# Bias by matmul, kernel rounding on two engines, and a shorter distance to the second pass in a conv and quantised dense kernel

## The chip, the cores and the metric

One core of a Trainium2 chip runs the whole kernel. The metric is the device time of one execution in microseconds (us). Five engines work side by side, each on its own list of instructions in order: PE (TensorE, matmuls and weight loads), DVE (VectorE), ACT (ScalarE), POOL (GpSimd) and SP (SyncE, which here only issues DMAs). They meet at semaphores: an instruction adds to one when it ends, and another engine waits for a count.

## The reference

`x` is 64 x 64 x 1024 (f32). A grouped convolution with 9 taps, a context term and a bias give the input of a dense layer of 1024 to 1024 whose input, weights, bias and output are all fake-quantised; its result is added to `x`.

```python
def _L0_cond_ref(x, c, weight, c_weight, bias):
    out = lax.conv_general_dilated(x, weight, window_strides=(1,), padding=[(4, 4)],
        dimension_numbers=('NCH', 'OIH', 'NCH'), feature_group_count=4)
    ctx = jnp.einsum('nd,od->no', c, c_weight)
    return out + ctx[:, :, None] + bias[None, :, None]

def _fake_quant(x, bits, axis):
    bound = float(2 ** (bits - 1) - 1)
    absmax = jnp.max(jnp.abs(x), axis=axis, keepdims=True)
    scale = absmax / bound
    return jnp.round(jnp.clip(x / scale, -bound, bound)) * scale

def _L0_ffn_ref(x, kernel, bias):
    xq = _fake_quant(x, bits=8, axis=-1)
    kq = _fake_quant(kernel, bits=8, axis=0)
    y = jnp.einsum('bsd,df->bsf', xq, kq)
    y = y + _fake_quant(bias, bits=16, axis=-1)[None, None, :]
    return _fake_quant(y, bits=8, axis=-1)

x = x + _L0_ffn_ref(_L0_cond_ref(x, ...), L0_ffn_kernel, L0_ffn_bias)
```

## The kernel before

The 4096 rows are cut into 32 tiles of 128 rows (8 samples by 16 channels of one group). A tile t goes through these stages, and each engine's list of them is written out by hand: a prologue, then a loop over steps k.

- SP loads the tile's windows (`xwin`, `load_xwin`, L174) and later its rows of x (`o_sb`, `load_x`, L191).
- ACT rounds the windows to a coarser f32 (`round_x`, x_hi, L296). POOL computes the rest, `x_lo = xwin - x_hi` (`split`, L233 to L241).
- PE convolves: `conv_start` (a context term from `ctx2`, L439, then x_hi with w_hi) and `conv_rest` (x_hi with w_lo, then x_lo with w_hi, all L425). The results of even and odd tiles lie in two halves of `conv_ps`.
- DVE takes the column maximum (`column_max`, L643), PE spreads it over the partitions (`spread_max`, L457), DVE makes the scales and the rounded levels a_int (`levels`, L661 to L673).
- PE transposes the levels into `turn_ps` (`turn_levels`, L468) and ACT takes them from there into `a_t` (`take_levels`, L326).
- PE multiplies with the quantised kernel kq in two halves of 512 columns, `dense(t, 0)` and `dense(t, 1)` (L482). Half 0 runs LAG = 2 steps behind the conv. Half 1, the second pass, runs `second_step(t)` = t + LATE less the number of `CATCH_UP` marks that t has reached, so before it is 5 steps behind first and 2 at the end. A step in which two tiles have their second pass is a catch-up step.
- DVE scales a half (`scale_half`, L629) and adds the bias to half 0 (`add_bias`, L638); POOL adds it to half 1 (L246). DVE takes the row maximum (`out_scale`, L696), ACT rounds to levels and back (`quantise`, L345 and L348), POOL adds x (`add_x`, L254), SP stores.

The dense kernel is prepared in the prologue, in eight blocks of 128 outputs. SP loads them in pairs (`load_k`). DVE's `k_levels(pair)` takes maxima, scales and inverses (L596 to L603), and rounds itself the blocks in `DVE_K` (L608), each of which adds one to the semaphore `k_rounded_dve`. ACT rounds those in `ACT_K` (`k_round`, L301). PE's `k_turn(user)` transposes a block into PSUM, and ACT's `k_take(user)` copies it into kq (L310). The ten users are `K_USERS = (0, 1, "scale0", 2, 3, 4, 5, 6, 7, "scale1")`: user 5 is block 4, user 9 is the second half of the output scales (L495, L308). Users from 5 on share one PSUM bank, and each of them waits for the take of the one before.

The bias is loaded into all 128 partitions by one DMA (`b_row`), DVE takes its scale (`bias_scale`, L614 to L620), and ACT makes its levels (`bias_levels`, L316 and L319).

The lists around the change, for DVE: k_levels(0), k_levels(1), column_max(0), bias_scale, levels(0), column_max(1), levels(1), column_max(2), scale_half(0,0), levels(2), add_bias(0,0), column_max(3), k_levels(2), scale_half(1,0), ... For PE, behind conv 2: turn(1), dense(0,0), conv 3, turn(2), dense(1,0), conv 4, k_turn(5), turn(3), k_turn(6), dense(2,0), conv 5, and so on, with each spread inside the next conv. In `split` POOL has one wait for the rounding of the kernel:

```python
def split(t):
    wait(pool, "hi_made", t + 1)
    wait(pool, "k_rounded_dve", 2 if t == 1 else 0)
    wait(pool, "conv_made", t - XSPLIT + 1)
```

## Time and profile before

| | us |
|---|---|
| median of 3 runs | 274.17 (273.69 to 274.66) |
| profiled execution | 273.69 |
| its span on the core | 272.0 |
| PE busy, share of the span | 251.7 (93%) |
| DVE busy | 222.0 (82%) |
| POOL busy | 193.9 (71%) |
| ACT busy | 159.9 (59%) |

All positions below are in us from the span's start. A row of the timeline has start, length, engine, line, operation, output and inputs, and the number of instructions that it merges; in brackets stands the idle time before it and what released it. The ends of matmuls are modelled and overlap with the next start, so PE is best read by its starts. PEld are the weight loads of PE. DMA queues and HBM are busy at most two thirds of the time behind the first 30 us.

### The profile page before, as it was taken

What the parts mean: (1) busy time and instruction counts of PE and PEld (TensorE: products, weight loads), DVE (VectorE), ACT (ScalarE), POOL (GpSimd) and SP (SyncE); (2) the same over time, 40 slices, a digit from 0 to 9 for tenths busy, and PEclk for the clock granted to TensorE, in tenths of its full rate; (3) what the DMA queues carried; (4) which work ended last, traced back from release to release, by engine and by line L of the source; (5) the groups of instructions that cost most, each with busy time, mean ns of one, the idle gap of its engine ahead of it and who ended that gap; (6) DMA issues with size and microseconds to landing.
All of it is one profiled execution on the core that took longest, in us unless ns stands there. A gap on an engine that the chain in (4) does not pass through costs nothing.

```text
span 272.0 us, 4081 instructions
## 1 busy us (share of the span) xinstructions
PE 251.7 (93%) x1350; PEld 163.3 (60%) x1372; DVE 222.0 (82%) x447; ACT 159.9 (59%) x170; POOL 193.9 (71%) x104
## 2 busy tenths in 40 slices
PE   7989999999999999999999999999999999999800
PEld 3576666666666666666656666656666666665400
DVE  1697799567888888888898889988899887888674
ACT  5386778325555655556575459655595557765651
POOL 2537333445888888859899798978889888844973
PEclk9999999999999999999999999999999999999985
DMA  7997962140456565666548466675556664444454
GB/s 237 407 397 283 303 239 96 65 155 2 147 202 203 216 205 199 227 232 198 203 186 269 163 225 232 239 278 158 199 204 244 232 232 157 154 155 157 155 210 176
DMA packets 15799, 56.04 MB, mean 206 GB/s; under 512 B 1954, under 2 KB 1954, under 8 KB 15778
## 3 DMA queue, kind: packets, MB, share of 16 engines
q1 hardware_dynamic: 15488, 55.71, 58.1%
q8 instruction: 11, 0.18, 0.2%
q14 instruction: 10, 0.08, 0.1%
q10 hardware_dynamic: 290, 0.07, 0.1%
HBM read 38.99 MB, written 16.78 MB: 205 GB/s over the span
## 4 chain that ended last, share of the span: by engine, by line
POOL 51%; issue 39%; DVE 4%; DMA 3%; SPq 0%; POOLq 0%; ACT 0%; DVEq 0%
POOL x_lo L238 27%; POOL y L246 15%; POOL o_sb L254 10%; DMA k_raw<-ffn_kernel 3%; DVE k_max L596 2%; DVE o_sb L705 1%; DVE y_max L696 0%; SPq L179 0%; DVE k_int L608 0%; DVE dense_ps L629 0%; ACT y_int L356 0%; DVE y L638 0%; DVE last_max L713 0%; DVEq L41 0%; POOLq L131 0%
## 5 line engine op out<-in xcount | busy, mean ns | idle before, releaser
L482 PE MATMUL dense_ps<-kq,a_t 128*128 128x512 bf16 x474 | 112.8, 379 | 1.9 <-ACT k_scale_b L308 0.6
L238 POOL TENSOR_TENSOR x_lo<-xwin,x_hi 128x1032 fp32r<-128x1032 f32 x32 | 76.7, 2398 | 43.1 <-ACT x_hi L296 36.7
L254 POOL TENSOR_TENSOR o_sb<-y,o_sb 128x1024 f32<-128x1024 f32 x31 | 73.7, 2381 | 24.7 <-ACT y L348 24.7
L482 PEld LDWEIGHTS dense_ps<-kq,a_t 128*128 128x128 bf16 x496 | 47.5, 101 | 46.2 <-issue 1.1
L326 ACT CAST a_t<-turn_ps 128x1024 bf16<-128x1024 int16 x32 | 32.4, 1012 | 63.3 <-PE turn_ps L468 63.3
L643 DVE TENSOR_REDUCE small_ps<-conv_ps 128x8 f32<-128x1024 f32 x32 | 39.4, 1230 | 22.6 <-PE conv_ps L425 22.6
L345 ACT ACTIVATE y_int<-y,y_inv 128x1024 int16<-128x1024 f32 x31 | 35.6, 1148 | 28.3 <-DVE y_inv L687 28.3
L246 POOL TENSOR_TENSOR y<-y,bq 128x512 f32<-128x512 f32 x33 | 41.8, 1272 | 1.0 <-DVE y L629 1.0
L696 DVE TENSOR_REDUCE y_max<-y 128x1 f32<-128x1024 f32 x31 | 37.5, 1210 | 2.2 <-POOL y L246 2.0
L673 DVE TENSOR_TENSOR a_int<-conv_ps,inv 128x1024 int16<-128x1024 f32 (+1 forms) x32 | 37.0, 1157 | 0.0
L348 ACT ACTIVATE y<-y_int,y_scale 128x1024 f32<-128x1024 int16 x31 | 35.7, 1152 | 1.0
L425 PE MATMUL conv_ps<-x_hi,w_lo 128*128 128x512 f32 x128 | 35.8, 401 | 0.0
L425 PE MATMUL conv_ps<-x_hi,w_hi 128*128 128x512 f32 x128 | 35.4, 398 | 0.0
L425 PE MATMUL conv_ps<-x_lo,w_hi 128*128 128x512 f32 x128 | 35.2, 397 | 0.0
L296 ACT CAST x_hi<-xwin 128x1032 fp32r<-128x1032 f32 x32 | 33.8, 1056 | 0.8 <-DMA xwin<-x_windows 0.8
L425 PEld LDWEIGHTS conv_ps<-x_lo,w_hi 128*128 128x128 f32 x128 | 24.1, 188 | 6.1
L425 PEld LDWEIGHTS conv_ps<-x_hi,w_hi 128*128 128x128 f32 x128 | 24.3, 190 | 4.7
L425 PEld LDWEIGHTS conv_ps<-x_hi,w_lo 128*128 128x128 f32 x128 | 23.8, 189 | 5.6
L439 PE MATMUL conv_ps<-select,ctx 128*128 128x512 f32 x64 | 25.7, 485 | 0.2 <-ACT x_hi L296 0.2
L629 DVE SCALAR_TENSOR_TENSOR dense_ps<-dense_ps,row_scale,k_scale_b 128x512 f32<-128x512 f32 x31 | 23.0, 743 | 3.0 <-PE dense_ps L482 2.9
L629 DVE SCALAR_TENSOR_TENSOR y<-dense_ps,row_scale,k_scale_b 128x512 f32<-128x512 f32 x31 | 23.0, 742 | 2.3 <-PE dense_ps L482 2.3
L638 DVE TENSOR_TENSOR y<-dense_ps,bq 128x512 f32<-128x512 f32 x31 | 21.1, 680 | 0.1
(65 smaller groups left out, 189.6 us busy)
## 6 DMA issues: line engine op xcount, KB each, us to landing
xwin<-x_windows SPq DMA_DIRECT2D x32, 516.0 KB, 4.5
o_sb<-x_rows SPq DMA_DIRECT2D x32, 512.0 KB, 4.6
out<-o_sb SPq DMA_DIRECT2D x31, 512.0 KB, 2.9
k_raw<-ffn_kernel SPq DMA_DIRECT2D x4, 1024.0 KB, 12.1
w_raw<-taps SPq DMA_DIRECT2D x2, 256.0 KB, 3.1
b_row<-ffn_bias SPq DMA_DIRECT2D x1, 512.0 KB, 12.1
...
```

Of the source, the lines that this page charges most:

```text
L238: pool.tensor_tensor(x_lo[:, at].rearrange("p n b -> p (n b)"), xwin[:, t % XWIN, :], x_hi[:, at].bitcast(F32).rearrange("p n b -> p (n b) ...
L246: pool.tensor_tensor(y[:, t % YRING, half(h)], y[:, t % YRING, half(h)], bq[:, half(h)], ALU.add).then_inc(s["biased1" if h else "biased0_ ...
L254: pool.tensor_tensor(o_sb[:, at, :], y[:, t % YRING, :], o_sb[:, at, :], ALU.add).then_inc(s["o_made"], 1)
L296: act.copy(x_hi[:, t % XSPLIT].rearrange("p n b -> p (n b)"), xwin[:, t % XWIN, :]).then_inc(s["hi_made"], 1)
L345: act.activation(y_int[:, t % 2], y[:, t % YRING, :], ACT.Copy, scale=y_inv[:, t % 2:t % 2 + 1]).then_inc(s["y_rounded"], 1)
L348: act.activation(y[:, t % YRING, :], y_int[:, t % 2], ACT.Copy, scale=y_scale[:, t % 2:t % 2 + 1]).then_inc(s["y_dequantised"], 1)
L425: mm = pe.matmul(conv_ps[:, at, hs, :].rearrange("p (n b) -> p n b", n=NH), w[:, ch, g].rearrange("p q o -> p (q o)"), x[:, x_at, hs * NH: ...
L482: mm = pe.matmul(dense_bank(t, h), a_t[:, t % LEVELS, q].rearrange("b j o -> b (j o)"), kq[:, q, half(h)], start=(q == 0), stop=(q == Q - 1))
L629: dve.scalar_tensor_tensor(out=to, in0=dense_bank(t, h), scalar=row_scale[:, t % RSRING:t % RSRING + 1], in1=k_scale_b[:, half(h)], op0=AL ...
L643: dve.tensor_reduce(cmax_ps, conv_ps[:, t % 2].rearrange("p h (n b) -> p (h n) b", b=BLOCKS), AX_X, ALU.max, apply_absolute_value=True).th ...
L673: dve.tensor_tensor(a_int[:, at, 0:mine * BLOCKS] .rearrange("p (n b) -> p n b", b=BLOCKS), conv_cols(at)[:, 0:mine, :], inv8[:, at, 0:min ...
L696: dve.tensor_reduce(y_max[:, at], y[:, t % YRING, :], AX_X, ALU.max, apply_absolute_value=True).then_inc(s["y_max_made"], 1)
```

## The change

The edits are these:

1. The bias comes as one row of one partition, by a DMA on ACT's queue, the first there. PE spreads it over the partitions by two matmuls with a row of ones, into the banks of `dense_ps`, between the first warm-up and the context's matmuls. DVE's bias_scale reads it from there and stands ahead of the context's copies; ACT's bias_levels stands behind round_x(0). `k_turn(0)` waits until the levels are read.
2. SP loads the third and fourth pair of kernel blocks earlier: k 2 ahead of window 2, k 3 ahead of window 3.
3. `DVE_K` is (2, 3, 4, 6), `ACT_K` (0, 1, 5, 7). `split(3)` waits for the third rounding of DVE and `split(4)` for the fourth.
4. `k_levels(2)` and `k_levels(3)` stand earlier on DVE, k_turns 3 to 9 earlier on PE, and ACT's rounds and takes with them. The loop starts one step earlier.
5. `LATE` is 4 and `CATCH_UP` (10, 16): the second pass runs 4 steps behind, later 3, and 2 from tile 16 on. `YRING` is 5, and x is loaded 2 steps behind instead of 3.

The diff, cut to its core:

```diff
-LAG, LATE, CATCH_UP = 2, 5, (10, 15, 20)
-XWIN, XSPLIT, LEVELS, YRING, ORING, RSRING = 4, 3, 6, 6, 6, 8
+LAG, LATE, CATCH_UP = 2, 4, (10, 16)
+XWIN, XSPLIT, LEVELS, YRING, ORING, RSRING = 4, 3, 6, 5, 6, 8
...
-ACT_K = (0, 1, 4, 5, 6, 7)
-DVE_K = (2, 3)
+ACT_K = (0, 1, 5, 7)
+DVE_K = (2, 3, 4, 6)
...
-        b_row = sb("b_row", [P, F], F32)
+        b_row = sb("b_row", [1, F], F32)
...
+        bias_ps = dense_ps[:].rearrange("p h f -> p (h f)")
...
             load_k(1)
             load_xwin(1)
+            load_k(2)
             load_xwin(2)
-            sp.dma_start(b_row[:], bias.partition_broadcast(P)).then_inc(s["b_in"], 16)
+            load_k(3)
             load_xwin(3)
-            load_k(2)
-            load_k(3)
...
-                wait(pool, "k_rounded_dve", 2 if t == 1 else 0)
+                wait(pool, "k_rounded_dve", {1: 2, 3: 3, 4: 4}.get(t, 0))
...
+            act.dma_start(b_row[:], bias.unsqueeze(0)).then_inc(s["b_in"], 16)
             act.dma_start(condt[:], cond_t).then_inc(s["cond_in"], 16)
...
             warm_up()
+            pe.wait_ge(s["b_in"], 16)
+            for h in range(2):
+                pe.matmul(dense_ps[:, h, :], ones[0:1, :], b_row[:, half(h)], start=True, stop=True
+                          ).then_inc(s["b_spread"], 1)
             pe.wait_ge(s["cond_made"], 1)
...
                 wait(pe, "k_taken", user if user >= 5 else (0, 0, 0, 1, 2)[user])
+                if user == 0:
+                    pe.wait_ge(s["b_rounded"], 1)
...
             conv_start(1)
+            k_turns(3, 4)
             spread_max(0)
-            k_turns(3, 4)
             conv_rest(1)
```

Three places in the lists. The first is POOL's splits of tiles 0 to 7, the subtraction that makes x_lo, with their waits. Before:

```order
L238 TENSOR_TENSOR x_lo<-xwin,x_hi 128x1032 [waits hi_made]
L238 TENSOR_TENSOR x_lo<-xwin,x_hi 128x1032 [waits k_rounded_dve,hi_made]
L238 TENSOR_TENSOR x_lo<-xwin,x_hi 128x1032 [waits hi_made]
L238 TENSOR_TENSOR x_lo<-xwin,x_hi 128x1032 [waits conv_made,hi_made] x5
L246 TENSOR_TENSOR y<-y,bq 128x512 [waits b_made,scaled1]
```

The same place now:

```order
L238 TENSOR_TENSOR x_lo<-xwin,x_hi 128x1032 [waits hi_made]
L238 TENSOR_TENSOR x_lo<-xwin,x_hi 128x1032 [waits k_rounded_dve,hi_made]
L238 TENSOR_TENSOR x_lo<-xwin,x_hi 128x1032 [waits hi_made]
L238 TENSOR_TENSOR x_lo<-xwin,x_hi 128x1032 [waits conv_made,k_rounded_dve,hi_made] x2
L238 TENSOR_TENSOR x_lo<-xwin,x_hi 128x1032 [waits conv_made,hi_made] x2
L246 TENSOR_TENSOR y<-y,bq 128x512 [waits b_made,scaled1]
```

The splits of tiles 3 and 4 have a wait for DVE's rounding that they did not have, and the first bias addition stands one split earlier.

The second is DVE behind column_max(2). Before, from the scaling of dense(0,0) to the kernel's third pair:

```order
L629 SCALAR_TENSOR_TENSOR dense_ps<-dense_ps,row_scale,k_scale_b 128x512
L661 TENSOR_REDUCE small_ps<-small_ps 128x8
L664 RECIPROCAL inv8<-small_ps 128x8
L666 ISA picked,row_scale<-small_ps,mask 128x8
L666 ISA row_scale 128x1
L673 TENSOR_TENSOR a_int<-conv_ps,inv8 128x1024
L638 TENSOR_TENSOR y<-dense_ps,bq 128x512
L643 TENSOR_REDUCE small_ps<-conv_ps 128x8
L651 SCALAR_TENSOR_TENSOR col_max<-small_ps,mask_q 128x64
L596 TENSOR_REDUCE k_max<-k_raw 128x2
L600 TENSOR_SCALAR k_scale<-k_max 128x1 x2
L603 RECIPROCAL k_inv<-k_scale 128x2
```

Now:

```order
L630 SCALAR_TENSOR_TENSOR dense_ps<-dense_ps,row_scale,k_scale_b 128x512
L607 TENSOR_REDUCE k_max<-k_raw 128x2
L611 TENSOR_SCALAR k_scale<-k_max 128x1 x2
L614 RECIPROCAL k_inv<-k_scale 128x2
L619 TENSOR_SCALAR k_int<-k_raw,k_inv 128x1024
L662 TENSOR_REDUCE small_ps<-small_ps 128x8
L665 RECIPROCAL inv8<-small_ps 128x8
L667 ISA picked,row_scale<-small_ps,mask 128x8
L667 ISA row_scale 128x1
L674 TENSOR_TENSOR a_int<-conv_ps,inv8 128x1024
L639 TENSOR_TENSOR y<-dense_ps,bq 128x512
```

The third pair stands right behind the scaling of dense(0,0), ahead of levels(2), and DVE's rounding of block 4 (L619) is part of it.

The third is PE, from conv 4's last part (x_lo with w_hi) to dense(0,1). Before, with conv 5 in it:

```order
L425 MATMUL conv_ps<-x_lo,w_hi 128x512 x4
L504 MATMUL dense_ps<-ident_b,k_int 128x128 x8
L468 MATMUL turn_ps<-ident_b,a_int 128x128 x8
L504 MATMUL dense_ps<-ident_b,k_int 128x128 x8
L482 MATMUL dense_ps<-kq,a_t 128x512 x8
L439 MATMUL conv_ps<-select,ctx2 128x512 x2
L425 MATMUL conv_ps<-x_hi,w_hi 128x512 x4
L457 MATMUL small_ps<-col_max,same_b 128x64
```

Now:

```order
L429 MATMUL conv_ps<-x_lo,w_hi 128x512 x4
L510 MATMUL dense_ps<-ident_b,k_int 128x128 x16
L472 MATMUL turn_ps<-ident_b,a_int 128x128 x8
L501 MATMUL dense_ps<-ident,k_scale 128x128 x4
L486 MATMUL dense_ps<-kq,a_t 128x512 x8
L461 MATMUL small_ps<-col_max,same_b 128x64
L486 MATMUL dense_ps<-kq,a_t 128x512 x8
```

Behind conv 4 stood k_turns 5 and 6 with a turn between them; now k_turns 7 and 8 stand there back to back (the row of 16), then turn(3) and k_turn(9).

## Rows read from the trace of the kernel before

**Rows 1.** Page, busy tenths of PE in 40 slices of the span.

```profile
PE   7989999999999999999999999999999999999800
```

**Rows 2.** Timeline of PE, conv 3, by start.

```profile
27.85 0.78 PE L439 MATMUL conv_ps<-select,ctx 128*128 128x512 f32 x2
...
30.58 1.10 PE L425 MATMUL conv_ps<-x_lo,w_hi 128*128 128x512 f32 x4
```

**Rows 3.** Timeline of DVE: two roundings, scale_half(0,0), third pair, the operation behind.

```profile
15.30 1.42 DVE L608 TENSOR_SCALAR k_int<-k_raw,k_inv 128x1024 int16<-128x1024 f32 x2
...
28.24 0.76 DVE L629 SCALAR_TENSOR_TENSOR dense_ps<-dense_ps,row_scale,k_scale_b 128x512 f32<-128x512 f32 x1 [0.75 <-PE dense_ps L482]
...
33.43 2.27 DVE L596 TENSOR_REDUCE k_max<-k_raw 128x2 f32<-128x2048 f32 x1
...
36.19 0.76 DVE L629 SCALAR_TENSOR_TENSOR dense_ps<-dense_ps,row_scale,k_scale_b 128x512 f32<-128x512 f32 x1
```

**Rows 4.** Timelines of ACT (one take) and PE, 45 to 60 us.

```profile
45.65 1.01 ACT L310 CAST kq<-dense_ps 128x1024 bf16<-128x1024 int16 x1 [0.22 <-PE dense_ps L504]
...
45.00 0.62 PE L504 MATMUL dense_ps<-ident_b,k_int 128*128 128x128 bf16 x8
...
49.80 0.33 PE L457 MATMUL small_ps<-col_max,same_b 128*128 128x64 f32 x2
50.73 1.89 PE L482 MATMUL dense_ps<-kq,a_t 128*128 128x512 bf16 x8 [0.60 <-ACT k_scale_b L308]
52.26 0.78 PE L439 MATMUL conv_ps<-select,ctx 128*128 128x512 f32 x2
...
59.60 0.78 PE L439 MATMUL conv_ps<-select,ctx 128*128 128x512 f32 x2
```

**Rows 5.** Timelines of the first 20 us: PE, weight loads, DVE, ACT.

```profile
6.25 3.78 PE L403 MATMUL turn_ps<-ident 128*128 128x512 f32 x4
...
8.97 0.34 PEld L439 LDWEIGHTS conv_ps<-select,ctx 128*128 128x128 f32 x1 [0.52 <-issue]
9.83 0.34 PEld L439 LDWEIGHTS conv_ps<-select,ctx 128*128 128x128 f32 x1 [0.52 <-issue]
10.26 0.98 PEld L425 LDWEIGHTS conv_ps<-x_hi,w_hi 128*128 128x128 f32 x4
...
6.36 0.23 DVE L580 CAST ctx_r<-small_ps 128x64 fp32r<-128x64 f32 x1 [4.14 <-PE small_ps L412]
...
7.14 0.69 DVE L585 TENSOR_TENSOR ctx<-small_ps,ctx_r 64x512 fp32r<-64x512 f32 x1
9.76 2.29 DVE L596 TENSOR_REDUCE k_max<-k_raw 128x2 f32<-128x2048 f32 x1 [1.93 <-DMA k_raw<-ffn_kernel]
...
18.16 1.21 DVE L614 TENSOR_REDUCE b_stat<-b_row 128x1 f32<-128x1024 f32 x1
...
19.67 0.21 DVE L661 TENSOR_REDUCE small_ps<-small_ps 128x8 f32<-128x64 f32 x1
...
12.53 2.19 ACT L301 ACTIVATE k_int<-k_raw,k_inv 128x1024 int16<-128x1024 f32 x2 [4.63 <-DVE k_inv L603]
```

**Rows 6.** Timeline of POOL, split(1), which waits for the second rounding.

```profile
16.87 2.39 POOL L238 TENSOR_TENSOR x_lo<-xwin,x_hi 128x1032 fp32r<-128x1032 f32 x1 [6.31 <-DVE k_int L608]
```

**Rows 7.** Timeline of PE: starts of conv 17, 18 and 19.

```profile
134.79 0.78 PE L439 MATMUL conv_ps<-select,ctx 128*128 128x512 f32 x2
...
142.42 0.78 PE L439 MATMUL conv_ps<-select,ctx 128*128 128x512 f32 x2
...
151.49 0.78 PE L439 MATMUL conv_ps<-select,ctx 128*128 128x512 f32 x2
```

**Rows 8.** Windows at the end: stretch, busy us of PE, PEld, DVE, ACT, POOL, PEclk, DMA.

```profile
258.00:260.00 2.00, 0.14 (x1) 0.00 (x0) 1.87 (x3) 1.97 (x2) 2.00 (x3) 1.00 0.23 96
260.00:262.00 2.00, 0.00 (x0) 0.00 (x0) 0.78 (x1) 0.20 (x1) 2.00 (x2) 1.00 1.00 332
262.00:264.00 2.00, 0.00 (x0) 0.00 (x0) 1.90 (x5) 1.13 (x1) 1.43 (x1) 0.76 0.24 96
```

More of the change, by code:

```diff
@@ L111, in build @@
             "k_max_made", "k_scale_made", "k_inv_made", "k_rounded_dve", "k_rounded_act",
-            "k_turned", "k_taken", "b_max_made", "b_scale_made", "b_inv_made",
+            "k_turned", "k_taken", "b_spread", "b_max_made", "b_scale_made", "b_inv_made",
             "b_rounded", "b_made",
@@ L209, in _ @@
                     load_xwin(k + XWIN - 1)
-                if there(k - 3):
-                    load_x(k - 3)
+                if there(k - 2):
+                    load_x(k - 2)
                 for t in outs(k - 1):
@@ L315, in bias_levels @@
                 act.wait_ge(s["b_inv_made"], 1)
-                act.activation(b_int[:], b_row[:], ACT.Copy, scale=b_stat[:, 2:3]
+                act.activation(b_int[:], bias_ps, ACT.Copy, scale=b_stat[:, 2:3]
                                ).then_inc(s["b_rounded"], 1)
@@ L359, in _ @@
             round_x(0)
+            bias_levels()
             k_round(0)
@@ L369, in _ @@
             round_x(4)
-            bias_levels()
-            take_levels(2)
-            round_x(5)
-            k_round(4)
             k_round(5)
             k_take(5)
+            round_levels(2)
+            take_levels(2)
+            k_take(6)
+            round_x(5)
+            k_round(7)
+            round_levels(3)
+            k_take(7)
+            k_take(8)
             take_levels(3)
-            k_take(6)
+            k_take(9)
             round_x(6)
-            k_round(6)
-            k_round(7)
-            k_take(7)
-            take_levels(4)
-            k_take(8)
-            k_take(9)
-            round_x(7)
-            for k in range(6, second_step(LAST) + 2):
+            round_levels(4)
+            for k in range(5, second_step(LAST) + 2):
                 if there(k - 1):
@@ L531, in _ @@
             conv_rest(3)
+            k_turn(5)
             turn_levels(2)
             dense(1, 0)
+            k_turn(6)
             conv_start(4)
@@ L536, in _ @@
             conv_rest(4)
-            k_turn(5)
+            k_turns(7, 8)
             turn_levels(3)
-            k_turn(6)
+            k_turn(9)
             dense(2, 0)
-            conv_start(5)
             spread_max(4)
-            conv_rest(5)
-            k_turn(7)
-            turn_levels(4)
-            k_turn(8)
-            dense(3, 0)
-            k_turn(9)
-            spread_max(5)
             dense(0, 1)
-            for k in range(6, TILES):
+            for k in range(5, TILES):
                 again = seconds(k)
@@ L578, in _, with bias_scale @@
                             ).then_inc(s["same_b_made"], 1)
+            def bias_scale():
+                dve.wait_ge(s["b_spread"], 2)
+                dve.tensor_reduce(b_stat[:, 0:1], bias_ps, AX_X, ALU.max,
+                                  apply_absolute_value=True).then_inc(s["b_max_made"], 1)
+                dve.wait_ge(s["b_max_made"], 1)
+                dve.tensor_scalar(b_stat[:, 1:2], b_stat[:, 0:1], 1.0 / 32767, TINY, ALU.mult,
+                                  ALU.max).then_inc(s["b_scale_made"], 1)
+                dve.wait_ge(s["b_scale_made"], 1)
+                dve.reciprocal(b_stat[:, 2:3], b_stat[:, 1:2]).then_inc(s["b_inv_made"], 1)
+            bias_scale()
             dve.wait_ge(s["ctx_mm"], 1)
@@ L610, in k_levels @@
                                           ).then_inc(s["k_rounded_dve"], 1)
-            def bias_scale():
-                dve.wait_ge(s["b_in"], 16)
-                dve.tensor_reduce(b_stat[:, 0:1], b_row[:], AX_X, ALU.max,
-                                  apply_absolute_value=True).then_inc(s["b_max_made"], 1)
-                dve.wait_ge(s["b_max_made"], 1)
-                dve.tensor_scalar(b_stat[:, 1:2], b_stat[:, 0:1], 1.0 / 32767, TINY, ALU.mult,
-                                  ALU.max).then_inc(s["b_scale_made"], 1)
-                dve.wait_ge(s["b_scale_made"], 1)
-                dve.reciprocal(b_stat[:, 2:3], b_stat[:, 1:2]).then_inc(s["b_inv_made"], 1)
             def scale_half(t, h):
@@ L725, in _ @@
             column_max(0)
-            bias_scale()
             levels(0)
@@ L731, in _ @@
             scale_half(0, 0)
+            k_levels(2)
             levels(2)
@@ L734, in _ @@
             column_max(3)
-            k_levels(2)
             scale_half(1, 0)
+            k_levels(3)
             levels(3)
             add_bias(1, 0)
-            column_max(4)
-            k_levels(3)
-            scale_half(2, 0)
-            levels(4)
-            add_bias(2, 0)
-            for k in range(5, TILES):
+            for k in range(4, TILES):
                 again = seconds(k)
```

## The prediction, made before the changed kernel ran

> **What bounds the kernel now.** I read the slices first: from the second slice to about 258 us PE stands at nine tenths or more in almost every one [rows 1]. So the end of the kernel is PE's last matmul plus a tail, and a change is worth what it adds to or takes from the time at which PE gets through its list. The tail (the last two tiles' scaling, rounding and stores) has the same orders on all engines before and after, since both versions end with a second pass two steps behind. Next I read PE's timeline by start times, since the printed ends are modelled and overlap. One full step of the main loop is 52.26 to 59.60, 7.34 us, with no gap [rows 4]. Only the prologue (up to 52.26) and the three catch-up steps leave room. The chain of waits leads mostly through POOL's split, but in most steps the split waits for ACT, which waits for PE, so it follows PE's pace and does not set it.
>
> **The mark.** All is counted from S, the start of `dense(0,0)`. Conv 3 starts at 27.85 [rows 2] and a dense half takes 1.53 (50.73 to 52.26) [rows 4], so S = 26.3. Conv 3's last part, which needs `x_lo` of tile 3, starts at 30.58, which is S+4.3 [rows 2]. From S to conv 6 (52.26) PE now takes 25.95.
>
> **The start.** The change puts two 128x512 f32 matmuls behind the first warm-up. Two such matmuls are four records; while the array is at its lower clock, weight loads are 0.86 apart (8.97 to 9.83), and at 10.26 four loads take 0.98 in all [rows 5]. So the pair costs 3.4 at 1.2 GHz, 1.7 at 2.4 GHz. The context matmuls and the second warm-up follow as before. What counts more is DVE: `bias_scale` now stands ahead of the context, at 5.1 + 3.4 + 0.2 = 8.7, takes 1.5 (18.16 to 19.67, the next operation) [rows 5], and the context copies after it 1.5 (6.36 to 7.83, the end of the one at 7.14) [rows 5]. `k_levels(0)` then starts at about 11.8 instead of 9.76, where it now starts when its data land: +2.0; with the pair at the upper clock it is about +0.4. Given back: bias_scale's 1.5 no longer stands between column_max(0) and levels(0); and PE's k_turns 3 and 4 move ahead of spread(0), so ACT's takes of them come sooner. Walking the queues on from there (k_round at 14.5, k_turn 0 at 15.7, levels(0) at 20.9, round_x(2) done at 23.2) puts S at 27.4 in the slow case and 26.2 to 26.5 in the quick one. I take **+0.6**, range -0.2 to +1.1. ACT's bias levels (2.3) fall into the gap of 4.6 that ACT has before its first k_round [rows 5], and cost nothing. The DMA of `b_row` leaves SP's queue, and the k pairs land sooner, but after 12.53 DVE never waits for a k pair now, so that is worth nothing.
>
> **The new waits, the main term.** `split(3)` and `split(4)` on POOL now wait for the third and fourth rounding on DVE. The third is block 4's, in `k_levels(2)`, and that stands behind `scale_half(0,0)`, which waits for `dense(0,0)`. So, from S:
> scale_half starts at S+1.9 (28.24) and takes 0.76 [rows 3]; k_levels(2) takes 2.76 from its reduce (33.43) to the operation behind it (36.19) [rows 3]; block 4's rounding 0.75 (two take 1.42) [rows 3]. The count is in at S+6.2. POOL starts 0.15 after such a count (rounding done at 16.72, split at 16.87) and takes 2.39 [rows 6]. With that `x_lo` of tile 3 is there, and PE goes on at S+8.7. It would have been ready for it at S+4.3: **+4.4** of idle PE. Nothing hides it, since PE takes its list in order, and turn(2), dense(1,0) and all behind them are queued behind conv 3's last part.
>
> Then the same once more. Conv 3's rest 0.95, k_turn(5) 0.45, turn(2) 0.45: dense(1,0) starts at S2 = S+10.55. levels(2) and add_bias(0,0) on DVE, 2.4 behind S+6.2, are done by then, and take_levels(1) long before. `k_levels(3)` stands behind scale_half(1,0), so `x_lo` of tile 4 is there at S2+8.7. PE in the meantime has dense 1.53, k_turn(6) 0.45, and conv 4's first parts 2.7, as conv 3's (27.85 to 30.58) [rows 2], so it stands ready at S2+4.7: **+4.0**.
>
> **k_turns 7, 8 and 9.** These share one PSUM bank, each waits for ACT's take of the one before, and 7 and 8 are now back to back. A turn is done 0.62 after its start (45.00) [rows 4], the take is 1.0 [rows 4], with hand-overs of about 0.1 it is 1.7 from turn to turn against 0.45 of PE's own work. Between 7 and 8 nothing lies: 1.25 idle. Between 8 and 9 lies turn(3) with 0.45: 0.8 idle. **+2.05**.
>
> **What goes.** Before, the same stretch has idle time too, more than the wait rows name, as the modelled ends cover some of it: scale1's take ahead of dense(0,1) makes 49.80 to 50.73, 0.93, of a spread of 0.15 [rows 4]. The whole follows from a count of the work between S and conv 6: five dense halves of 1.6 on average, three convs with a spread each of 3.65, three turns and four k_turns of 0.45, scale1's 0.9 and a last spread, 23.3 of the 25.95: **-2.65**. In the new order these places are hidden behind the two long waits. One catch-up step less: before, conv 18 to conv 19 (142.42 to 151.49) is 9.07 against 7.34, 1.73 for a second pass which costs 1.54 in a regular step: **-0.2** [rows 7]. And two steps behind a catch-up DVE has two `out_scale` in a row, its column_max comes late, and the step is 134.79 to 142.42, 7.63: 0.28 too long [rows 7]. One of the three goes: **-0.3**. `YRING` 5 and the earlier loads of x move with the shorter distance to the second pass, so they add no wait: add_bias(t,0) still waits for an add_x of one step before.
>
> **Sum**: 0.6 + 4.4 + 4.0 + 2.05 - 2.65 - 0.2 - 0.3 = +7.9. The profiled execution took 273.69, 0.48 under the median of before. 273.69 + 7.9 = 281.6; since the median of before lies above its profiled run, I put that of after a little above too, at 281.9.
>
> **Rivals.**
> (a) The forecast, 281.9, with 280.8 to 283.2 from the start term and 0.5 on each wait. It follows from program order, and each duration has a row. 0.63.
> (b) The array's clock falls in one of the two waits. At the end PE stops at 258.2, and the granted clock is 1.00 through 262 and 0.76 in the next 2 us, so it fell at about 263, 4.8 us after the last matmul [rows 8]. My gaps are 4.4 and 4.0, shorter, but that is one observation, and it does not say that less never does. Price: behind the second warm-up, started at 6.25, loads are still slow at 9.83 and quick at 10.26, so PE worked 4 us at 1.2 GHz [rows 5]; 4 us at half speed lose 2.0. One fall gives 283.9, two 285.9. 0.30, most of it for one.
> The Trainium skill, "TensorE: Matmul & The Clock Gate", HAM oscillation, says that an idle stretch of PE of this kind returns the array to its half clock, and that it then has to be worked warm again; its rule speaks for (b), the trace's one fall came only after a longer idle time.
> (c) The split's waits cost nothing, for instance because DVE comes to k_levels(2) early. Then the change gives 281.9 - 8.4 = 273.5, within what can be told from before. The point: the third count must be in by S+1.8, not S+6.2, but scale_half(0,0) alone starts at S+1.9. 0.03.
> (d) Faster: the two waits and the take chain of k_turns 7 to 9 are both hidden, PE's list runs without gaps. Price: 273.7 + 0.6 - 2.65 - 0.5 = 271.2. Its mechanism is the earlier k data with half of the rounding on DVE, so that ACT's takes fall under the convs. It decides at the same point as (c), and on a take shorter than PE's work between two turns, which is 0 between 7 and 8. 0.04.
>
> **Numbers.** The likeliest is 281.9. For 8 in 10 the range takes all of (a) and (b)'s single fall: 280.5 to 284.6. Differences under 0.3% (0.8 us) can't be told from none: faster 0.04, same 0.03, slower 0.93.
>
> **What will show it.** In the changed kernel's profile POOL's x_lo should wait twice for DVE's k_int L619, each 3 to 6 us; PE should be idle for about 4 us before the x_lo part of conv 3 and again in conv 4; two idle spells of about 1 us should stand at k_turns 8 and 9; conv 6 should start near 62, with dense(1,1) already done; from there on 7.34 a step, with long steps at 13 and 18 only. If matmuls behind the gaps take twice their time, (b) holds. I am wrong if the splits of tiles 3 and 4 end before PE has conv 3's and conv 4's first parts behind it, or if the main loop's step is no longer 7.34.

## The result, and the profile after

| | before | after |
|---|---|---|
| median of 4 runs | 273.93 us | 287.23 us (285.89 to 289.47) |
| profiled execution | 273.69 us | 288.39 us |
| its span | 272.0 us | 286.7 us |
| mean granted clock of PE | 0.984 | 0.942 |

The changed kernel is slower: 1.050 times the time of before, with a 95% interval of 1.044 to 1.056. That is 13.3 us by the medians, 14.7 by the profiled executions, where 281.9 had been forecast, with a range up to 284.6. The direction and the place were right, the size was not.

The page of after, whose PE slices answer to [rows 1]. Each slice is 7.2 us, and PEclk is the granted clock in tenths:

```profile
span 286.7 us, 4113 instructions
PE 259.6 (91%) x1376; PEld 168.1 (59%) x1376; DVE 223.6 (78%) x449; ACT 158.2 (55%) x168; POOL 193.9 (68%) x104
...
PE   7899584899999999999999999999999999999800
...
PEclk9599959589999999999999999999999999999985
```

Behind the eighth slice PE reads 9 throughout until the tail, as before. All that was lost lies ahead of that, in the prologue. PE's busy share there falls to 5, 8, 4 and 8 tenths, and the clock line has three slices of 5: the second slice, and one behind each of the two gaps. Half of 2.4 GHz, 1.2 GHz, was granted there.

PE's timeline of after through the prologue (start, duration, instruction, idle time before it in brackets). It answers to [rows 2] and [rows 4]:

```profile
28.16 1.89 PE L486 MATMUL dense_ps<-kq,a_t 128*128 128x512 bf16 x8
...
31.41 1.19 PE L429 MATMUL conv_ps<-x_hi,w_lo 128*128 128x512 f32 x4
36.82 2.07 PE L429 MATMUL conv_ps<-x_lo,w_hi 128*128 128x512 f32 x4 [4.22 <-POOL x_lo L238]
38.70 1.08 PE L510 MATMUL dense_ps<-ident_b,k_int 128*128 128x128 bf16 x8
...
40.42 2.64 PE L486 MATMUL dense_ps<-kq,a_t 128*128 128x512 bf16 x8
...
44.92 1.19 PE L429 MATMUL conv_ps<-x_hi,w_lo 128*128 128x512 f32 x4
49.83 2.07 PE L429 MATMUL conv_ps<-x_lo,w_hi 128*128 128x512 f32 x4 [3.72 <-POOL x_lo L238]
51.71 1.08 PE L510 MATMUL dense_ps<-ident_b,k_int 128*128 128x128 bf16 x8
53.89 1.04 PE L510 MATMUL dense_ps<-ident_b,k_int 128*128 128x128 bf16 x8 [1.10 <-ACT kq L311]
...
56.03 2.08 PE L501 MATMUL dense_ps<-ident,k_scale 128*128 128x128 f32 x8 [0.25 <-ACT kq L311]
57.90 2.44 PE L486 MATMUL dense_ps<-kq,a_t 128*128 128x512 bf16 x8
...
61.88 0.78 PE L443 MATMUL conv_ps<-select,ctx 128*128 128x512 f32 x2
...
69.23 0.78 PE L443 MATMUL conv_ps<-select,ctx 128*128 128x512 f32 x2
```

The two long waits stand where they were forecast, 4.22 and 3.72 us, both released by POOL's `x_lo`. What was not in the sum is the durations behind them: the same four matmuls that take 1.19 ahead of a gap take 2.07 behind it, and eight transposes take 1.08 against 0.62 before [rows 4].

Why POOL was late, on DVE's and POOL's timelines of after; it answers to [rows 3] and [rows 6]:

```profile
30.09 0.76 DVE L630 SCALAR_TENSOR_TENSOR dense_ps<-dense_ps,row_scale,k_scale_b 128x512 f32<-128x512 f32 x1 [0.74 <-PE dense_ps L486]
30.76 2.27 DVE L607 TENSOR_REDUCE k_max<-k_raw 128x2 f32<-128x2048 f32 x1
...
33.52 0.75 DVE L619 TENSOR_SCALAR k_int<-k_raw,k_inv 128x1024 int16<-128x1024 f32 x1
...
46.53 0.75 DVE L619 TENSOR_SCALAR k_int<-k_raw,k_inv 128x1024 int16<-128x1024 f32 x1
...
34.41 2.36 POOL L238 TENSOR_TENSOR x_lo<-xwin,x_hi 128x1032 fp32r<-128x1032 f32 x1 [7.96 <-DVE k_int L619]
47.41 4.70 POOL L238 TENSOR_TENSOR x_lo<-xwin,x_hi 128x1032 fp32r<-128x1032 f32 x2 [10.65 <-issue]
```

This is the forecast chain: dense(0,0), its scaling, the maxima of the third pair, the rounding of block 4, the split of tile 3, and PE 8.66 us after its own start of dense(0,0) (8.7 forecast). The second time POOL names no releaser, but its split of tile 4 starts at 47.41, 0.13 behind the end of DVE's rounding of block 6 (46.53 + 0.75).

The windows of after around the two gaps, one us each (stretch; busy us of PE, PEld, DVE, ACT, POOL; PEclk; DMA share; GB/s). They answer to [rows 8]:

```profile
34.00:35.00 1.00, 0.00 (x0) 0.00 (x0) 0.96 (x6) 0.67 (x1) 0.59 (x1) 1.00 0.00 0
35.00:36.00 1.00, 0.00 (x0) 0.00 (x0) 1.00 (x2) 0.00 (x0) 1.00 (x1) 0.55 0.00 0
...
41.00:42.00 1.00, 1.00 (x4) 0.30 (x2) 0.00 (x0) 0.73 (x1) 0.00 (x0) 0.53 0.00 0
...
48.00:49.00 1.00, 0.00 (x0) 0.00 (x0) 1.00 (x2) 0.00 (x0) 1.00 (x1) 0.88 0.00 0
...
58.00:59.00 1.00, 1.00 (x4) 0.35 (x3) 0.00 (x0) 0.86 (x2) 0.00 (x0) 0.50 0.00 0
59.00:60.00 1.00, 1.00 (x6) 0.43 (x5) 0.00 (x0) 0.68 (x1) 0.24 (x1) 1.00 0.00 0
```

The last matmul ahead of the first gap ends at 32.60 (31.41 + 1.19). A window of which 0.55 is granted was at full clock for a tenth of it, so the fall was at about 35.1, 2.5 us after PE stopped; the second was at about 48.8, 2.6 us after the end at 46.1. [rows 8] had shown one fall, 4.8 us after PE's end, and the forecast leaned on that. The clock came back at 41.9 and at 59.0, which is 5.1 and 9.2 us after PE's restarts; the second time PE stood still for 1.10 and 0.25 in between, for ACT's takes.

The start of after, PE, DVE and ACT; it answers to [rows 5]:

```profile
4.79 1.98 PE L411 MATMUL dense_ps<-b_row,ones 1*128 1x512 f32 x4
...
6.81 1.23 DVE L581 TENSOR_REDUCE b_stat<-dense_ps 128x1 f32<-128x1024 f32 x1 [4.58 <-PE dense_ps L411]
...
8.13 0.30 ACT L286 COPY cond<-condt 128x128 f32<-128x128 f32 x1 [3.37 <-DMA cbias<-cond_bias]
...
8.48 0.69 PE L414 MATMUL small_ps<-cwt,cond 128*128 128x64 f32 x2 [1.71 <-ACT cond L286]
...
11.33 2.29 DVE L607 TENSOR_REDUCE k_max<-k_raw 128x2 f32<-128x2048 f32 x1
```

```profile
7.00:8.00 1.00, 0.00 (x0) 0.00 (x0) 1.00 (x1) 0.00 (x0) 0.00 (x0) 0.90 1.01 382
8.00:9.00 1.00, 0.52 (x2) 0.50 (x2) 0.35 (x3) 0.87 (x3) 0.00 (x0) 0.50 1.00 401
```

The bias matmuls were cheap here (1.98, at the full clock). What was late in this execution is the condition: its three small loads now stand behind the bias row on ACT's queue and are in at 8.1. PE's context matmuls, DVE's context copies and the first maxima (11.33 against 9.76 [rows 5]) follow from that. In the windows the clock falls at 7.8, only 1.0 us after the last bias matmul (4.79 + 1.98), and the second slice of the page reads 5. From 8.48 to the first gap PE never waits again: at dense(0,0) it is late by its own list, not by DVE.

The profiled 14.7 us by marks, each start read off the rows above; "forecast" is the sum of the prediction. Its "near 62" for conv 6 is 62.2: 52.26 with the terms up to there, and 1.54 for dense(1,1), which now stands ahead of conv 6.

| stretch | forecast | after | over |
|---|---|---|---|
| S, start of dense(0,0) | 26.9 | 28.16 | +1.25 |
| S to the `x_lo` part of conv 3 | 8.7 | 8.66 | 0.0 |
| from there to dense(1,0) | 1.85 | 3.60 | +1.75 |
| dense(1,0) to the `x_lo` part of conv 4 | 8.7 | 9.41 | +0.7 |
| from there to conv 6 (forecast: 62.2 less the sum above) | 16.05 | 19.40 | +3.35 |

Together 7.0 over the forecast. The last three lines, 5.8 in all, are the stretches in which the clock was at half. From conv 6 on the kernel is as forecast: steps of 7.34, and long ones only at the two catch-ups and, with two regular steps between, once behind each. PE's timeline there, answering to [rows 7]:

```profile
120.64 0.78 PE L443 MATMUL conv_ps<-select,ctx 128*128 128x512 f32 x2
129.71 0.78 PE L443 MATMUL conv_ps<-select,ctx 128*128 128x512 f32 x2
...
144.41 0.78 PE L443 MATMUL conv_ps<-select,ctx 128*128 128x512 f32 x2
152.04 0.78 PE L443 MATMUL conv_ps<-select,ctx 128*128 128x512 f32 x2
```

### The profile page after: what moved, and what is told of

Same layout as the page of the kernel before. It is cut to its first block, busy times and chain, and to the rows that moved or that the text cites. A ratio compares the mean times of both kernels' runs of the same rounds, so it can differ in the third digit from the quotient of the medians.

```text
span 286.7 us, 4113 instructions
## 1 busy us (share of the span) xinstructions
PE 259.6 (91%) x1376; PEld 168.1 (59%) x1376; DVE 223.6 (78%) x449; ACT 158.2 (55%) x168; POOL 193.9 (68%) x104
## 4 chain that ended last, share of the span: by engine, by line
POOL 46%; issue 37%; DVE 2%; POOLq 0%; ACT 0%; DVEq 0%
POOL x_lo L238 22%; POOL y L246 14%; POOL o_sb L254 10%; DVE o_sb L706 1%; DVE y_max L697 0%; DVE dense_ps L630 0%; ACT y_int L357 0%; DVE y L639 0%; DVE last_max L714 0%; DVEq L41 0%; POOLq L132 0%; POOLq L253 0%; DVE y_scale L685 0%; DVE y_inv L688 0%; DVE y_max L720 0%
## 5 line engine op out<-in xcount | busy, mean ns | idle before, releaser
L486 PE MATMUL dense_ps<-kq,a_t 128*128 128x512 bf16 x496 | 118.0, 382 | 0.0
L486 PEld LDWEIGHTS dense_ps<-kq,a_t 128*128 128x128 bf16 x496 | 48.2, 102 | 45.9 <-issue 1.8
L346 ACT ACTIVATE y_int<-y,y_inv 128x1024 int16<-128x1024 f32 x31 | 35.6, 1147 | 26.2 <-DVE y_inv L688 26.2
L429 PE MATMUL conv_ps<-x_lo,w_hi 128*128 128x512 f32 x128 | 37.2, 414 | 7.9 <-POOL x_lo L238 7.9
L246 POOL TENSOR_TENSOR y<-y,bq 128x512 f32<-128x512 f32 x33 | 41.9, 1274 | 3.0 <-DVE y L630 3.0
L429 PE MATMUL conv_ps<-x_hi,w_hi 128*128 128x512 f32 x128 | 35.6, 400 | 0.0
L429 PEld LDWEIGHTS conv_ps<-x_lo,w_hi 128*128 128x128 f32 x128 | 24.9, 197 | 14.9 <-POOL x_lo L238 8.8
L443 PE MATMUL conv_ps<-select,ctx 128*128 128x512 f32 x64 | 25.8, 485 | 0.0
L472 PE MATMUL turn_ps<-ident_b,a_int 128*128 128x128 bf16 x256 | 20.8, 226 | 0.7 <-issue 0.7
```

The costliest lines, as they stand in the source:

```text
L246: pool.tensor_tensor(y[:, t % YRING, half(h)], y[:, t % YRING, half(h)], bq[:, half(h)], ALU.add).then_inc(s["biased1" if h else "biased0_ ...
L346: act.activation(y_int[:, t % 2], y[:, t % YRING, :], ACT.Copy, scale=y_inv[:, t % 2:t % 2 + 1]).then_inc(s["y_rounded"], 1)
L429: mm = pe.matmul(conv_ps[:, at, hs, :].rearrange("p (n b) -> p n b", n=NH), w[:, ch, g].rearrange("p q o -> p (q o)"), x[:, x_at, hs * NH: ...
L486: mm = pe.matmul(dense_bank(t, h), a_t[:, t % LEVELS, q].rearrange("b j o -> b (j o)"), kq[:, q, half(h)], start=(q == 0), stop=(q == Q - 1))
```

## The experiments

The kernel before ran beside each on the same chip; ratios are against it, with their 95% intervals. Diffs are against after unless it says before.

**1. The two new waits of the split taken away, the order kept** (`e1_no_wait`); with one kept (`e2_one_wait`).

```diff
-                wait(pool, "k_rounded_dve", {1: 2, 3: 3, 4: 4}.get(t, 0))
+                wait(pool, "k_rounded_dve", 2 if t == 1 else 0)     # e1
+                wait(pool, "k_rounded_dve", {1: 2, 3: 3}.get(t, 0)) # e2
```

> The changed kernel with the waits of split(3) and split(4) for the kernel's rounding taken away (tile 1's stays, as before). Theory: these two waits hold PE for 4.2 and 3.7 us and the lower clock behind them costs about 5.8 more, so some 13.5 of the 13.3 us lost go: 274.7 us, out of 273.9 + 1.85 (dense(0,0) starts at 28.16, not 26.3) + 2.05 (idle at k_turns 8 and 9) - 2.65 - 0.5. PE's gaps before the x_lo part of conv 3 and 4 are gone and its clock stays up. Rival: the loss comes mostly from the rest (order of the k_turns, bias in front, second pass 4 behind, YRING 5): then it stays over 280.

> The changed kernel with the wait of split(4) alone taken away; split(3) keeps its own. Theory: one gap of 4.3 us stays, and one fall of the clock with half of the 5.8 us: 274.7 + 4.3 + 2.9 = 281.9. Rival (one gap alone does not bring the clock down, it took both): 279.0. Second rival: the second gap is only put off from the first, since DVE's k_levels(3) is late anyway: no gain over the changed kernel.

Measured: e1 280.6 us, 1.0255 (1.0212 to 1.0297); e2 282.99 us, 1.0332 (1.0276 to 1.0387). Without its waits the change still costs 7 us. I had 274.7, so about half of the loss isn't the split's wait. e2 took 283.0 against the 281.9 expected: it keeps one gap (4.24), the clock falls behind that gap and comes back at 41.8, and does not fall again. So one gap is enough to bring it down, and the rival that it takes both is out. PE's timeline of e1, the rows in which it waited between 30 and 52 us:

```profile
34.65 0.61 PE L510 MATMUL dense_ps<-ident_b,k_int 128*128 128x128 bf16 x8 [0.90 <-DVE k_int L619]
36.21 0.62 PE L472 MATMUL turn_ps<-ident_b,a_int 128*128 128x128 bf16 x8 [0.95 <-DVE a_int L674]
44.40 0.61 PE L510 MATMUL dense_ps<-ident_b,k_int 128*128 128x128 bf16 x8 [1.64 <-DVE k_int L619]
46.11 0.96 PE L510 MATMUL dense_ps<-ident_b,k_int 128*128 128x128 bf16 x8 [1.11 <-ACT kq L311]
48.18 1.84 PE L501 MATMUL dense_ps<-ident,k_scale 128*128 128x128 f32 x8 [0.25 <-ACT kq L311]
```

PE now waits for the same DVE work directly: k_turn(5), which the change put right behind conv 3, needs block 4, and turn(2) needs `a_int`, which stands on DVE behind the whole of `k_levels(2)`. dense(1,0) starts 8.5 us after dense(0,0), where my terms without the wait give 10.55 - 4.4 = 6.15. So 2.3 of the 4.4 of the first wait lay over another wait for the same chain. The clock fell once in e1 too, at 46.2, behind the two waits at 44.40 and 46.11, and was back at 49.6. And DVE's timeline of e1 shows that taking the wait away has a price:

```profile
33.76 0.75 DVE L619 TENSOR_SCALAR k_int<-k_raw,k_inv 128x1024 int16<-128x1024 f32 x1
...
42.24 2.01 DVE L619 TENSOR_SCALAR k_int<-k_raw,k_inv 128x1024 int16<-128x1024 f32 x1
```

The second rounding ran while POOL's split ran (41.31 to 43.71), and took 2.01 instead of 0.75. e2 and e4, which also lack the wait of tile 4, show 2.00 each; wherever the wait stands it is 0.75 or 0.76. The Trainium skill, "GPSIMD Engine Reference", specification table, says that GpSimd shares its SBUF interfaces with VectorE and that the contention concerns DVE instructions in a 2-port mode or with two SBUF inputs; the pair of rows agrees with a contention, of 1.26 us here, though no row shows in which mode the rounding ran. Keeping the two apart is what the wait does.

**2. The context loads first** (`e4_cond_first`): e1 with the bias row last on ACT's queue.

```diff
-            act.dma_start(b_row[:], bias.unsqueeze(0)).then_inc(s["b_in"], 16)
             act.dma_start(condt[:], cond_t).then_inc(s["cond_in"], 16)
...
+            act.dma_start(b_row[:], bias.unsqueeze(0)).then_inc(s["b_in"], 16)
```

> As e1, and the DMA of the bias row stands behind the three context loads on ACT's queue, as the last, not the first. Theory A: the context's loads landed at 8.1 us (before: 4.7) since one more DMA stands ahead of them: then they land by 5.2, S moves from 28.2 to about 27.2, 273.6 us. Theory B: they are late since SP's queue now has the third and fourth kernel pair earlier, or for no reason of the order: then it stays at 8.1 and at e1's time, 274.7. Against: the bias row lands later, and PE's bias matmuls with it.

Measured: 280.63 us, 1.0248 (1.0215 to 1.0281), no better than e1. ACT's and PE's timelines of e4:

```profile
4.79 0.30 ACT L286 COPY cond<-condt 128x128 f32<-128x128 f32 x1
...
5.90 3.78 PE L411 MATMUL dense_ps<-b_row,ones 1*128 1x512 f32 x4 [0.69 <-DMA b_row<-ffn_bias]
```

The reading was right, the remedy wasn't. The condition is there at 4.79 instead of 8.13, so the bias row on the queue was what held it; but PE takes its list in order, the bias matmuls now wait until 5.90, run at half clock for 3.78, and the context matmuls come at 9.60 instead of 8.48. One of the two rows is late either way. dense(0,0) starts at 28.46, 0.3 later than in after, with the condition 3.3 us sooner: the condition's place on the queue is not what S hangs on alone.

**3. The bias part alone, on the kernel before** (`e5_bias_only`).

```diff
@@ against before @@
+            act.dma_start(b_row[:], bias.unsqueeze(0)).then_inc(s["b_in"], 16)
             act.dma_start(condt[:], cond_t).then_inc(s["cond_in"], 16)
...
             warm_up()
+            pe.wait_ge(s["b_in"], 16)
+            for h in range(2):
+                pe.matmul(dense_ps[:, h, :], ones[0:1, :], b_row[:, half(h)], start=True, stop=True
+                          ).then_inc(s["b_spread"], 1)
...
-            bias_scale()      (and ahead of the context on DVE instead)
```

> The kernel before with the first part of the change alone: the bias as one row by ACT's queue, spread by two matmuls ahead of the context's, bias_scale ahead of DVE's context copies, bias_levels behind round_x(0), k_turn(0) waiting for them, and no bias DMA on SP. Theory: this part delays conv 0 by about 3 us and dense(0,0) by 1.9, and PE never gets it back: 275.8. Rival: the delay is taken up by the idle spells of the prologue (2.65 us in all), and bias_scale is gone from between column_max(0) and levels(0): 273.9 to 274.5.

Measured over 10 runs: 276.17 us, 1.0057 (1.003 to 1.0083). The bias part costs 1.5 us by medians; in the profiled execution, which at 274.29 is the quickest of the ten, dense(0,0) is 0.56 late. It is a loss, and the interval puts it between 0.8 and 2.3 us, a tenth or so of the whole.

**4. PE's gaps filled** (`e3_filled`, `e9_all_filled`): after with idle matmuls (the identity by itself, into a bank that is free then) ahead of the two `x_lo` parts; e9 also puts one ahead of k_turn 8 and of k_turn 9. The waits all stay; only PE isn't idle in them.

```diff
+FILL = {3: (5, 5), 4: (7, 4)}
...
+                    if x is x_lo and t in FILL:
+                        wait(pe, "k_taken", FILL[t][0])
+                        for i in range(FILL[t][1]):
+                            pe.matmul(dense_ps[:, 1, :].rearrange("p (i f) -> p i f", f=P),
+                                      ident[:], ident[:].unsqueeze(1).to_broadcast([P, JH, P]),
+                                      start=True, stop=True)
```

> The changed kernel with both waits, but PE multiplies five and four times more (128x512 f32 into a free bank, about 0.85 us each at 2.4 GHz) ahead of the x_lo part of conv 3 and 4, where it would be idle. Theory: the waits stay as long, but the clock stays at 2.4 GHz, so the 5.8 us of slow work behind them go: 281.5, the sum of the prediction with the later start. Rival: what follows the gaps is slow for another reason (takes, queues), or the extra matmuls delay x_lo's part: 286 to 288.

> As e3 (changed kernel, both waits, five and four more matmuls in the two gaps) and one more f32 matmul of 512 and one of 256 columns ahead of k_turns 8 and 9, where PE idles 1.1 and 0.7 us. In e3's profile the clock still fell behind these two, and scale1's k_turn and dense(2,0) took 1.36 and 3.04 instead of 0.9 and 1.73: 1.8 us. Theory: with them filled the clock stays up through the whole prologue: 283.5 - 1.8 = 281.7, and what is left over before is waits alone. Rival: the lower clock there has another cause, or the filling delays what follows by as much: 283.5 or more.

Measured: e3 283.52 us, 1.0364 (1.0301 to 1.0428); e9 282.7 us, 1.0315 (1.0281 to 1.0348). Windows of e3 and then of e9 over the second gap and what follows:

```profile
48.00:52.00 4.00, 2.60 (x20) 1.45 (x19) 2.04 (x3) 1.01 (x1) 3.18 (x2) 1.00 0.54 180
52.00:56.00 4.00, 3.34 (x25) 2.32 (x23) 0.00 (x0) 2.92 (x4) 0.00 (x0) 0.75 0.91 332
56.00:60.00 4.00, 4.00 (x18) 2.11 (x17) 1.97 (x6) 0.54 (x1) 2.37 (x1) 0.83 0.10 24
```

```profile
48.00:52.00 4.00, 3.64 (x32) 2.13 (x31) 1.46 (x2) 2.29 (x3) 1.58 (x1) 1.00 0.93 349
52.00:56.00 4.00, 3.95 (x24) 2.43 (x25) 1.25 (x6) 2.19 (x3) 1.40 (x1) 1.00 0.57 182
56.00:60.00 4.00, 4.00 (x23) 3.05 (x22) 2.49 (x4) 0.00 (x0) 2.25 (x2) 1.00 0.51 166
```

With only the long gaps filled (281.5 expected) the clock still fell, at about 54, behind the short waits at k_turns 8 and 9. With those filled too it stays at 1.00 from 16 us to the end of the prologue. e9 is the prediction's sum made real: every wait of the change at full clock. Its conv 6 starts at 63.57, dense(0,0) at 28.0 (conv 3 at 29.54, less a dense half of 1.54), 35.6 us apart; the sum had 62.2 - 26.9 = 35.3. After has 41.1 there, so the clock cost 5.5 between the two marks. After less e9 is 4.5 us by medians, and 1.85% or 5.1 us by the two ratios.

**5. The wait made shorter** (`e6_short_max`): the maxima of the third and fourth pair are taken over 64 of 1024 columns, so those blocks' scales leave out the other columns, and DVE is done some 2 us sooner.

```diff
-                dve.tensor_reduce(k_max[:, fs], k_raw[:, fs, :], AX_X, ALU.max,
+                dve.tensor_reduce(k_max[:, fs], k_raw[:, fs, 0:Q * P if pair < 2 else 64], AX_X, ALU.max,
```

> The changed kernel, waits and all, but the maxima of the third and fourth pair of kernel blocks are taken over 64 columns instead of 1024, so its levels of blocks 4 to 7 are not the reference's: DVE's k_levels(2) and k_levels(3) take 1.2 us less per block, some 2.1 us less in all for each pair's reduce (2.28 to about 0.2). Theory: the gaps ahead of x_lo follow DVE's chain one to one, 4.2 to 2.1 and 3.7 to 1.6, and with short gaps most of the 5.8 us of slow clock goes too: 287.2 - 4.2 - 4 to 5.8 = 277.2 to 279. Rival: the gaps come from POOL or from the x windows' loads and not from DVE's chain: they stay at about 4.

Measured: 281.43 us, 1.025 (1.0205 to 1.0295), where 277.2 to 279 had been expected. PE's timeline of e6:

```profile
34.85 1.98 PE L429 MATMUL conv_ps<-x_lo,w_hi 128*128 128x512 f32 x4 [2.24 <-POOL x_lo L238]
...
45.05 1.96 PE L429 MATMUL conv_ps<-x_lo,w_hi 128*128 128x512 f32 x4 [1.73 <-POOL x_lo L238]
```

The waits shrank by 2.0 each, so their length is DVE's work. But both matmul groups behind them still take 1.98 and 1.96 instead of 1.1: the clock fell behind gaps of 2.24 and 1.73. Halving the gap doesn't keep the clock from falling. It came back sooner, though: it was at half for 3.4 us each time (35.0 to 38.4, 45.2 to 48.6), against 6.8 and 10.2 in after. So of the 5.8 us by medians (6.9 by the ratios) that e6 is quicker than after, 4.0 are the waits and the rest is clock.

**6. All late roundings back on ACT** (`e7_act_rounds`): e1 with the old split of the kernel blocks, the new order of PE kept. And the same **with the old bias part** (`e11_old_bias`: its DMA on SP's queue, `bias_scale` behind column_max(0), no bias matmuls).

```diff
-ACT_K = (0, 1, 5, 7)
-DVE_K = (2, 3, 4, 6)
+ACT_K = (0, 1, 4, 5, 6, 7)
+DVE_K = (2, 3)
...
+            k_round(4)
             k_round(5)
...
+            k_round(6)
             k_round(7)
```

> As e1 (no waits on tiles 3 and 4), and blocks 4 and 6 are rounded by ACT as before, so DVE rounds 2 and 3 only. In e1's profile DVE's rounding of block 6 took 2.01 us instead of 0.75 while POOL's split ran beside it, and k_turn(5), turn(2) and k_turn(7) waited for DVE. Theory: DVE has 0.75 + 2.0 us less ahead of levels(2) and levels(3), which gives 2 us or so back: 278.5; ACT rounds two blocks in a row behind k_inv (2.2 us), which takes a part. Rival: ACT's two roundings are later than DVE's one, k_turns 5 and 7 move back by 0.4 to 1.1 each, and it stays at e1's 280.6 or goes over it.

> As e7 (changed kernel without the two waits, blocks 4 and 6 rounded by ACT), with the whole bias part as before: DMA of all 128 partitions on SP, no bias matmuls, bias_scale and bias_levels at their old places. What is left of the change is the order of the prologue, the earlier kernel loads, and the second pass 4 steps behind. Theory: the start is as before, dense(0,0) near 26.5, and the bias part cost here what it cost alone (e5, 1.5): 276.1, so still over before, since PE waits for the kernel's turns. Rival: without the bias part the rest is a gain: under 273.9.

Measured: e7 277.6 us, 1.0102 (1.0045 to 1.0159); e11 276.46 us, 1.010 (1.0067 to 1.0133). Two more roundings on DVE, between scale_half and levels, cost 1.5% on top of what e7 has, about 4 us, and that has in it the fall of the clock in e1, which e7 does not have behind dense(0,0). e11 is 1.1 us under e7, but on another chip with a quicker before, and the ratios are equal. The traces do tell the two apart: dense(0,0) starts at 28.50 in e7 and at 27.06 in e11, and conv 6 29.83 and 29.81 us later, so the bias part costs 1.44, all of it ahead of dense(0,0). What stays in e11, 1.0%, is the rest of the change together: the new order of the prologue on PE, DVE and ACT, the earlier kernel loads, and the second pass 4 steps behind; no run takes these apart. Its PE timeline has waits of 1.29 and 0.76 for ACT's `k_int` and 1.24 and 0.66 for ACT's takes, 3.95 in all at k_turns 5, 7, 8 and 9, with the granted clock at 1.00 there; ahead of dense(0,0) that execution has a spell at half clock, from 15.8 to 19.2.

**7. DVE's kernel work earlier, the waits kept** (`e8_k_early`).

```diff
             column_max(0)
+            k_levels(2)
             levels(0)
...
             levels(1)
+            k_levels(3)
             column_max(2)
             scale_half(0, 0)
-            k_levels(2)
...
-            k_levels(3)
```

> The changed kernel with its waits, but on DVE k_levels(2) stands between column_max(0) and levels(0), and k_levels(3) between levels(1) and column_max(2), so the third and fourth rounding are done before POOL comes to the splits of tiles 3 and 4. Theory: the waits cost nothing then; dense(0,0) moves from 28.2 to 29.7, spread(2) waits 1.3 us for DVE, conv 6 starts near 57.9 instead of 69.2, and the clock stays up but for the k_turns: 277.2. Rival: DVE is the bound of the prologue wherever the two pairs stand, so the time is only moved: 280 or more, as e1.

Measured: 277.65 us, 1.0109 (1.0079 to 1.014). With its counts in early the split's waits never hold PE, with the wait instructions unchanged (POOL's splits of tiles 2 and up all wait for ACT's x_hi): the cost was where the third and fourth rounding stand on DVE. The new waits cost nothing in themselves where the count comes early. The work isn't free there either: k_levels(2) holds back levels(0), and in the profiled execution (at 281.38 the slowest of the five) PE waits 2.44 us for the first `a_int`:

```profile
27.68 0.91 PE L472 MATMUL turn_ps<-ident_b,a_int 128*128 128x128 bf16 x8 [2.44 <-DVE a_int L674]
```

The window from 28 to 32 us of that execution has a granted clock of 0.59. The other four took 277.36 to 277.68.

**8. A better version of before** (`e10_split_k`), from what e1 and e8 showed: on the kernel before, the maxima of the third and fourth pair are taken block by block in DVE's idle places, and the third k pair is loaded ahead of window 3.

```diff
@@ against before @@
             column_max(1)
+            k_maximum(4)
             levels(1)
             column_max(2)
+            k_maximum(5)
             scale_half(0, 0)
...
```

> The kernel before with the maxima of the third and fourth pair taken block by block: block 4's between column_max(1) and levels(1), 5's between column_max(2) and scale_half(0,0), where DVE now idles 0.97 and 0.75 us, 6's and 7's ahead of scale_half(1,0) and of k_levels(3); the third pair is loaded ahead of window 3. Theory: DVE is what holds PE between 38 and 51 us (turn(3) waits for a_int, k_turn 8 and scale1 follow), and it gets 2.3 us free there: PE's idle of about 1.2 us goes, 272.7 to 273.3 against 273.9. Rival: each maximum (1.14) is longer than the idle spot, levels(1) and levels(2) come later and PE waits there instead: 274 or more.

Measured over 12 runs: 273.43 us, 0.9984 (0.9965 to 1.0004), not to be told from before. The waits for `a_int` at conv 4 are gone, but waits of 0.66 for ACT's takes (39.93 and 47.32) took their place, and conv 6 starts at 52.87 against before's 52.26. Of that, 0.75 is there already at dense(0,0) (27.06 against 26.3): in this execution the clock was at half from 15.6 to 19.0, behind a wait of 1.40 for ACT's `k_int`. From dense(0,0) to conv 6 it is 25.8 against 25.95. So ACT's takes look like the next limit of the prologue, which no run here tests. No version beat the kernel before.

## Why the prediction was wrong, and where it was right

**Right, by the rows and e9.** The chain behind the first wait (S+8.66 for S+8.7); the second wait (in e9, at full clock, conv 6 at S+35.6 for S+35.3, which holds both waits, k_turns 7 to 9 and what goes); the main loop (7.34 a step); the long steps at 13 and 18 only, each with one too long by 0.3 three steps on. From conv 6 to the last pair of dense halves after takes 199.95 us and before 202.27: 1.54 of the 2.3 is the second pass that is now ahead of conv 6, and 0.8 is what the shorter list gave back, where 0.2 and 0.3 were put. The late step behind the third catch-up, the one that went, was 0.6 too long (197.56 to 205.49), twice the 0.3 of the one that was read.

**Step that failed: the clock, rival (b).** I named it, gave it 0.30 with most of it for one fall, and bounded my range by one. It was the case that came, with both falls. Two parts of the step were off. Its chance rested on the 4.8 us of [rows 8], which the text itself called one observation; after's clock fell 2.5 us after the last matmul, e6's behind a gap of 1.73. And its price of 2.0 a fall came from a stretch in which PE worked without a break; here 5.1 us at half clock followed the first restart, and 9.2 the second, where PE was held up by the takes. Two falls cost 5.5 in the profiled execution, by e9's marks, and 4.5 to 5.1 in the medians, not 4.0. The Trainium skill, "TensorE: Matmul & The Clock Gate", HAM oscillation, says that idle stretches of this kind return the array to its half clock and that the penalty is then paid each time; after's two falls agree with that against the weight that I gave to the one row.

**Step that failed: the start.** +0.6 was forecast, and S came 1.85 late: 1.7 to 2.2 in e1, e2, e4, e6, e7 and e9, and 3.3 in e3's profiled execution. I took DVE's list as what sets S, had PE at k_turn(0) by 15.7 in the slow case, and counted the bias matmuls as if DVE's delay covered them. They lie on PE's own list. In e9 the bias matmuls run at half clock from 5.14 to 8.9, the context matmuls follow at once at 8.85 (5.02 before), and PE comes to k_turn(0) at 16.71 and to dense(0,0) at 28.0 without one wait; e2 is the same with 28.33. In after the matmuls took only 1.98, but the bias row at the front of ACT's queue, which the walk did not take, held the condition to 8.13, the clock fell in that wait, and S is 28.16. So the queue is the cause in executions with a quick pair and the pair itself in those with a slow one, and the time is lost either way.

**Step that failed, though it left the sum alone: what the waits cover.** I priced the two waits as +8.4 and said that without them (rival (c)) the change would be worth 273.5, before's own time. e1 has no such waits and takes 280.6. In the prediction "these places are hidden behind the two long waits" was said only of before's old idle; it holds as well for the new waits of PE for `k_int` and `a_int` that k_turn(5) and the place of k_levels(2) make. As a sum of terms in series it came out right, since only the longest of waits that run at the same time counts. As an account of causes it was wrong: taken away one after the other, by their ratios, of the 5.0% the clock is 1.85 (e9), the split's waits 0.6 (e1), DVE's two roundings 1.5 (e7), and 1.0 is left for the rest of the change (e7 and e11). By the intervals of the ratios each of these differences is good to some 0.5 to 0.7 only. The shares hang on the order in which they are taken, too; e1 also had 3.4 us at half clock, so the split's own share is somewhat more and that of the roundings less.

**Open.** The bias part costs 1.5 us in e5 and 1.44 by the traces of e7 and e11, yet the ratios of those two, taken on different chips, are equal; that isn't settled. Nor is why the array's clock is up from 4.8 us in some executions (the bias matmuls at 1.98) and not in others (3.78 in e2, e3, e4, e8 and e9), nor why much the same waits bring it down in one execution and not in another (below). This may make some of the spread from run to run. Up to the first change of the clock its rows read 1.00 in every execution, also where matmuls take twice their time (3.78 for the four of the bias in e9), so for the first microseconds half clock is read from the durations. What PE's order, the earlier loads and the second pass are worth each was not run.
